# The output products of a four-layer decoder: which of them stand before, between and after the last 128 recurrence steps

## The chip, the cores and the metric

One core of a Trainium2 chip runs the whole program. The metric is the device time of one execution in microseconds (us); the kernel before takes 1422.95 us (median of 3 runs, 1422.67 to 1423.09).

## The reference

Four layers run over a batch of 4 sequences of 512 rows of 256 float32 numbers: a Mamba-2 block with cross-attention, two more cross-attentions, and a fourth layer that ends in a nonlinear recurrence. Only the end of the fourth layer is touched here:

```python
xn = _layernorm(x, g2, beta2)
U = (xn @ W_in.T + b_in) @ Bmat                    # 64 numbers per row
def step(s, u_t):
    s = jax.nn.silu(s @ A.T) + u_t
    return (s, s)
_, states = jax.lax.scan(step, zeros((4, 64)), U.transpose(1, 0, 2))
x = residual + jnp.einsum('tbs,sh->bth', states, Cmat)
return x + (program_probs.mean(axis=1) @ W_prog.T + b_prog)[:, None, :]
```

Each of the 512 steps needs the state before it, for all four batches at once. The output is the state times a 64x256 matrix, plus a row for each batch, plus the residual.

## The kernel before

The 512 rows are cut into four parts of 128 rows (`NCH = 4`, `P = 128`). The kernel goes through 160 groups of attention heads (`NQ`, the loop over `Q`), part by part. The recurrence of a part needs `U` of that part for all batches, so the steps of parts 0 to 2 are woven into the attention of the next part. The last part has nothing after it: its 128 steps run alone, at the very end ("lone steps": TensorE L2005 to L2011, ScalarE L1027 to L1029). A lone step is four small float32 matmul instructions on a 64x4 state (two column groups of 32, each in two passes), then one Silu on ScalarE, and each waits for the other (`e_z`, `e_r`).

An output product (16 in all, number `i = 4*part + batch`) multiplies 128 states of one batch with `cm` (68x256: the 64 rows of Cmat and four rows for the batches' own rows, which the states' rows 64 to 67 pick out). Its stationary operand is `SS[:, c*P:(c+1)*P, b]`: `SS` lies as time by batch, so the 128 columns of one batch stand four elements apart. Each float32 product is two passes, each a weight load and a matmul. VectorE adds the product to the residual in `RES`, and SyncE sends the row block out.

The order on each engine is written out by hand. `at_point` and `Chains` walk over points `f` (6 for each head group on TensorE, 7 on ScalarE); a chain is the rest of the layer for one batch: normalising sums (`rdT`), output projection (`wo`), transpose of the normalised rows (`tp`), first product with `win3` (`q`), second product with `bmat3` (`u_u`), whose copy on ScalarE (L945) makes `U`. At the last 18 points of TensorE stand the chains of batches 2 and 3 of part 3. `EARLY_OUT` (L265) says behind which point each of the products 0 to 11 is issued: 0 and 1 at 3, 2 at 4, 3 and 4 at 8, 5 and 6 at 10, 7 and 8 at 12, 9 and 10 at 15, 11 at 18. `PRELOAD_AT` (point 14) puts A times U of the last part into the bank of the lone steps for three batches (L1881); `last_preload(1)` (L1885) adds the fourth batch after its `U` is there, and then the lone steps begin. The attention's last transposes and its last `values` product (L1960) stand between points 0 and 2. On ScalarE the table of Silu is loaded by a small activation (L1022) ahead of the last chains.

After the last lone step VectorE makes the states of the whole part (L1516), TensorE does the four products of part 3 (L2015), VectorE adds them one by one (L1520), and four transfers go out (L536).

Of the kernel before, what the change touches and what calls it, by code (L numbers as in the profile page):

```python
# [12 lines left out]
ALU = mybir.AluOpType  # L13
ACT = mybir.ActivationFunctionType
# [3 lines left out]
NB = 4  # L18
# [243 lines left out]
    return {name[2:]: at for name, at in step.items() if name.startswith("n_")}  # L262


EARLY_OUT = {POINTS["PE"] * NQ + at: outs for at, outs in {3: (0, 1), 4: (2,), 8: (3, 4), 10: (5, 6), 12: (7, 8), 15: (9, 10), 18: (11,)}.items()}  # L265
PRELOAD_AT = POINTS["PE"] * NQ + 14

# [18 lines left out]
def build(nc, x, ctx_in, probs, maskf, pack, kd, vd, out):  # L286
    with ExitStack() as stack:
        def sb(name, shape, dt=F32):
            return stack.enter_context(nc.sbuf_tensor(name, shape, dt))
# [191 lines left out]
        @block.sync  # L481
        def _(sp):
            def load_ctx(b):
                sp.dma_start(CX[:, b * NCH:(b + 1) * NCH, :], ctx_in[b].rearrange("(k p) d -> p k d", p=P)
                             ).then_inc(sem(f"cin{b}"), 16)

            def load_x(b):
                sp.dma_start(res_by_b[:, :, b, :], x[b].rearrange("(k p) d -> p k d", p=P)).then_inc(sem(f"xin{b}"), 16)

            def load_weights(i, name):  # L490
                sp.dma_start(W[:, CUTS[i]:CUTS[i + 1]], pack[:, CUTS[i]:CUTS[i + 1]]).then_inc(sem(name), 16)

# [8 lines left out]
            sp.dma_start(pb, probs.rearrange("b (k p) s -> p b k s", p=P)).then_inc(sem("pb_in"), 16)  # L501
            for b in range(2, NB):
                load_ctx(b)
                load_x(b)

            for k in range(NT):
                b, kt = divmod(k, NCH)
                sp.wait_ge(sem("c_dve"), k + 1)
                sp.dma_start(kd[b, :, :, kt * P:(kt + 1) * P], KS[k % 2]).then_inc(sem(f"c_st{k % 2}"), 16)
                sp.dma_start(vd[b, :, kt, :], VS[k % 2]).then_inc(sem(f"c_st{k % 2}"), 16)  # L510
                if k == 3:
                    sp.wait_ge(sem("mod_dve"), 6)
                    for i in range(3):
# [23 lines left out]
            sp.wait_ge(sem("o_out"), 16 * NT)  # L537

        @block.gpsimd
        def _(pool):  # L540
# [17 lines left out]
                                        ALU.pow).then_inc(sem("x_rs"), 1)  # L558

            def sum_probs():  # L560
                pool.wait_ge(sem("pb_in"), 16)
# [104 lines left out]
        def _(act):  # L666
# [331 lines left out]
            for Q in range(NQ + 1):  # L998
# [20 lines left out]
                at_point(Q, 6)  # L1019
                if Q == 0:  # L1020
                    picks()
            nc.scalar.activation(warm[:, :], col("b32", 0), ACT.Silu)  # L1022
            for f in chains.after_last():
                chains.at(f)

            act.wait_ge(sem("e_half"), 1)
            for j in range(P):  # L1027
                act.wait_ge(sem("e_z"), j + 1)
# [3 lines left out]
        def _(dve):  # L1032
# [483 lines left out]
            nc.vector.tensor_tensor(SS[0:S3, T - P:, :], R2[0:S3, 1:, :], UT[:, T - P + 1:, :], ALU.add).then_inc(sem("e_half"), 1)  # L1516
            for b in range(NB):
                dve.wait_ge(sem("o_mm"), (NCH - 1) * NB + b + 1)
                row = RES[:, (NCH - 1) * NB + b, :]
                nc.vector.tensor_tensor(row, row, ps[:, b, 0:D], ALU.add).then_inc(sem("o_row"), 1)  # L1520

        @block.tensor
        def _(pe):
# [364 lines left out]
            def early_outs(f):  # L1888
                if f == PRELOAD_AT:
                    last_preload(0)  # L1890
                for i in EARLY_OUT.get(f, ()):
                    c, b = divmod(i, NB)
                    pe.wait_ge(sem("r_ss"), c + 1)
                    if i == 8:
                        pe.wait_ge(sem("u_cv"), NQ)
                    if i == 10:
                        pe.wait_ge(sem("u_out"), NB * NCH - 1)
                    mm(early_out(i), SS[:, c * P:(c + 1) * P, b], cm[:, :], start=True, stop=True).then_inc(sem("o_mm"), 1)

            def state_step(c, j, by_32=False):  # L1900
                n = c * P + j
# [103 lines left out]
            for j in range(P):  # L2005
# [6 lines left out]
            pe.wait_ge(sem("o_row"), (NCH - 1) * NB)  # L2012
            pe.wait_ge(sem("e_half"), 2)
# [89 lines left out]
```

## Time and profile before

| | us |
|---|---|
| median of 3 runs | 1422.95 |
| the profiled execution | 1422.86 |
| its span (first to last instruction) | 1421.2 |
| TensorE matmul busy | 1301.6 (92%) |
| TensorE weight loads busy | 979.1 |
| VectorE busy | 1051.9 |
| ScalarE busy | 1034.3 |
| GpSimd busy | 203.8 |

The span is one profiled execution of the program; the rest of its 1422.86 us lies around it. A busy time is the sum over the whole span, and tells little of the last 90 us, where the change is: there one engine works at a time. Matmul and weight load are separate rows of TensorE (PE and PEld). Microseconds in the views count from the start of the span.

### The profile page before, as it was taken

To read this page: it belongs to the slowest core of one execution; us is meant where nothing else is said; L and a number is where in the kernel's file an instruction comes from. 1 tells how busy PE (TensorE), PEld (TensorE's weight loads), DVE (VectorE), ACT (ScalarE), POOL (GpSimd) and SP (SyncE) were. 2 spreads that over 40 slices of the span, in tenths; PEclk is the share of its full clock that TensorE was granted. 3 is DMA by queue.
4 is the path that set the end of the run, shared out by engine and by line. 5 is a ranking of instruction groups with operands and counts; after the bars stand their busy time and mean duration, and the time that the engine had idled before them with its cause. 6 is when DMAs were issued, how large, how long until landed. Compare 5 with 4: busy or idle time off the path is not lost.

```text
span 1421.2 us, 36574 instructions
## 1 busy us (share of the span) xinstructions
PE 1301.6 (92%) x13656; PEld 979.1 (69%) x13656; DVE 1051.9 (74%) x2340; ACT 1034.3 (73%) x3180; POOL 203.8 (14%) x313
## 2 busy tenths in 40 slices
PE   7999999998999889999989999998899999889855
PEld 6787766666676556778766777776677777667633
DVE  4776777866788888778888877888888788888500
ACT  4556687866787778778777877887787778778532
POOL 2000121110001430000053000005300000350000
PEclk9999999999999999999999999999999999999955
DMA  9222230003121112222111211310112121110100
GB/s 315 79 100 83 79 118 1 1 1 134 47 91 59 35 62 86 61 61 74 48 32 61 91 46 46 91 61 31 61 61 75 46 84 38 62 31 31 46 1 16
DMA packets 69887, 90.47 MB, mean 64 GB/s; under 512 B 5520, under 2 KB 58896, under 8 KB 69328
## 3 DMA queue, kind: packets, MB, share of 16 engines
q1 hardware_dynamic: 69600, 87.87, 19.1%
q8 instruction: 110, 1.80, 0.5%
q14 instruction: 65, 0.53, 0.1%
q0 software_dynamic: 112, 0.26, 0.1%
HBM read 71.33 MB, written 16.78 MB: 62 GB/s over the span
## 4 chain that ended last, share of the span: by engine, by line
PE 75%; DVE 9%; ACT 8%; issue 5%; DMA 1%; SPq 0%; POOL 0%; ACTq 0%; DVEq 0%
PE ps L1530 21%; PE ps L1931 12%; PE ps L1960 10%; PE ps L1544 8%; PE ps L1537 8%; DVE arena L1472 3%; PE ps L2009 3%; PE ps L1914 3%; ACT arena L962 2%; ACT arena L969 2%; PE ps L1612 2%; PE ps L1768 2%; PE ps L1749 2%; ACT R L1029 2%; DVE arena L1128 2%
## 5 line engine op out<-in xcount | busy, mean ns | idle before, releaser
L962 ACT ACTIVATE arena<-ps,nmax 128x512 f32<-128x512 f32 x640 | 435.6, 687 | 4.4 <-DVE nmax L1455 1.7
L1530 PE MATMUL ps<-W,arena 128*128 128x128 f32 x2896 | 426.5, 281 | 8.8 <-ACT arena L962 3.6
L1530 PEld LDWEIGHTS ps<-W,arena 128*128 128x128 f32 x2896 | 319.6, 143 | 143.2 <-issue 110.5
L969 ACT COPY arena<-ps 128x512 f32<-128x512 f32 x320 | 187.4, 586 | 157.3 <-PE ps L1530 154.1
L1449 DVE TENSOR_REDUCE nmax<-ps 128x1 f32<-128x512 f32 x320 | 208.5, 685 | 87.5 <-PE ps L1931 51.3
L1472 DVE COPY arena<-ps 128x512 f32<-128x512 f32 x320 | 213.5, 687 | 31.1 <-PE ps L1530 21.9
L1960 PE MATMUL ps<-arena 128*32 128x128 f32 x5120 | 172.9, 276 | 36.7 <-ACT arena L969 36.0
L1931 PE MATMUL ps<-W,arena 32*128 32x512 f32 x1280 | 182.5, 637 | 18.2 <-DVE arena L1472 14.3
L1455 DVE TENSOR_REDUCE nmax<-ps 128x2 f32<-128x1024 f32 x160 | 193.8, 1211 | 0.3
L1960 PEld LDWEIGHTS ps<-arena 128*32 128x32 f32 x5120 | 130.0, 109 | 68.0 <-ACT arena L969 64.2
L552 POOL TENSOR_TENSOR st<-st,W 128x1 f32<-128x1 f32 x80 | 44.4, 555 | 831.9 <-DVE st L1059 824.2
L962 ACT ACTIVATION_READ_ACCUMULATOR arena<-ps,nmax 128x1 f32 x640 | 130.5, 204 | 0.0
L1914 PEld LDWEIGHTS ps<-R,at 128*128 128x128 f32 x612 | 92.4, 190 | 34.7 <-DVE R L1434 23.9
L1914 PE MATMUL ps<-R,at 128*128 128x4 f32 x612 | 95.6, 227 | 3.3 <-DVE R L1434 3.0
L1537 PE MATMUL ps<-arena,W 128*128 128x128 f32 x704 | 97.2, 280 | 0.9 <-ACT arena L767 0.7
L954 ACT ACTIVATE th<-ps 64x4 f32<-64x4 f32 x384 | 64.3, 167 | 45.6 <-PE ps L1914 39.4
L1434 DVE SCALAR_TENSOR_TENSOR R<-th,ps 64x4 f32<-64x4 f32 x384 | 56.4, 147 | 51.2 <-ACT th L954 46.7
L1544 PE MATMUL ps<-W,arena 128*128 128x256 f32 x352 | 93.0, 386 | 1.3 <-ACT arena L862 0.7
L1537 PEld LDWEIGHTS ps<-arena,W 128*128 128x128 f32 x704 | 86.0, 191 | 5.2 <-issue 3.2
L1931 PEld LDWEIGHTS ps<-W,arena 32*128 32x128 f32 x1280 | 52.6, 183 | 36.2 <-issue 20.9
L1544 PEld LDWEIGHTS ps<-W,arena 128*128 128x128 f32 x352 | 60.6, 191 | 9.7 <-issue 3.3
L1544 PE MATMUL ps<-W 128*128 128x256 f32 (+1 forms) x320 | 66.5, 358 | 0.0
(254 smaller groups left out, 1693.7 us busy)
## 6 DMA issues: line engine op xcount, KB each, us to landing
W<-keys SPq DMA_DIRECT2D x48, 512.0 KB, 3.6
arena<-values SPq DMA_DIRECT2D x48, 512.0 KB, 5.0
keys<-W SPq DMA_DIRECT2D x16, 448.0 KB, 3.0
values<-W SPq DMA_DIRECT2D x16, 448.0 KB, 3.6
W<-keys SPq DMA_DIRECT2D x16, 256.0 KB, 2.8
arena<-values SPq DMA_DIRECT2D x16, 256.0 KB, 3.3
W<-in_pack SPq DMA_DIRECT2D x1, 3180.0 KB, 10.0
CX<-in_ctx SPq DMA_DIRECT2D x4, 512.0 KB, 12.0
```

The source lines that it names most:

```text
L954: nc.scalar.activation(th3[:, :], psR[0:S3, NB * j:NB * (j + 1)], ACT.Tanh, scale=0.5).then_inc(sem("r_th"), 1)
L962: nc.scalar.activation(Pr[:, a, :], ps[:, a, :], ACT.Exp, bias=nmax[:, u % 32:u % 32 + 1], accum_out=den[:, u % 32:u % 32 + 1]).then_inc(s ...
L969: nc.scalar.copy(PT[:, (4 * Q + a) % 8, :, :].rearrange("p k n -> p (k n)"), psT).then_inc(sem("u_ev_act"), 1)
L1449: nc.vector.tensor_reduce(nmax[:, u % 32:u % 32 + 1], ps[:, a, :], AX, ALU.max, negate=True).then_inc(sem("u_mx"), 1)
L1455: nc.vector.tensor_reduce(nmax[:, u % 32:u % 32 + 2], ps[:, 2:4, :], AX, ALU.max, negate=True).then_inc(sem("u_mx"), 1)
L1472: nc.vector.tensor_copy(PT[:, (4 * Q + a) % 8, :, :].rearrange("p k n -> p (k n)"), ps[:, a, :]).then_inc(sem("u_ev_dve"), 1)
L1530: ins = nc.tensor.transpose(dst[:, k * P:(k + 1) * P], src[:, k * P:(k + 1) * P], ident)
L1537: ins = mm(dst[:, g * P:(g + 1) * P], w(wname, KD)[:, kk, g * P:(g + 1) * P], src[:, kk, :], start=kk == 0, stop=kk == KD - 1)
L1544: ins = mm(dst, src[:, kk, :], w(wname, parts)[:, kk, at_col:at_col + n], start=kk == 0, stop=kk == parts - 1)
L1914: mm(psR[:, NB * j:NB * (j + 1)], at2[:, :], R2[:, j, :], start=False, stop=True, skip_group_check=True).then_inc(sem("r_z"), 1)
L1931: ins = mm(ps[:, g, :], qT[b][rows, q, :], Ks[G % 4][rows, l.key_group(q), :], start=True, stop=l is not L0)
L1960: ins = mm(psT[32 * g:32 * g + 32, 0:P], Vs[G % 4][:, kt, first:first + 32], PT[:, (4 * Q + g) % 8, kt, :], start=kt == 0, stop=kt == NCH - 1)
```

## The change

Products 0 to 7 stay ahead of the lone steps, at other points and in other banks. Products 8 to 11 are issued between lone steps, each in two halves of 128 columns: the first half behind step 6, then one every 8 steps (`LATE_AT`, the last behind step 62). Of part 3, the first 96 rows of each batch are four products, also in halves, behind steps 99, 102, ... 120 (`FULL_AT`). The last 32 rows of all four batches are gathered into one 128-column stationary operand (`last_SS`, stored batch by batch without gaps) and are one product after the last step; the residual rows for it are copied by four transfers into `ends` beforehand. The load of the Silu table moves behind one more chain item. The preload moves from point 14 to 12.

```diff
-EARLY_OUT = {... {3: (0, 1), 4: (2,), 8: (3, 4), 10: (5, 6), 12: (7, 8), 15: (9, 10), 18: (11,)} ...}
-PRELOAD_AT = POINTS["PE"] * NQ + 14
+EARLY_OUT = {... {0: (0,), 1: (1,), 5: (2,), 8: (3, 4, 5), 15: (6,), 17: (7,)} ...}
+PRELOAD_AT = POINTS["PE"] * NQ + 12
+ENDS = P // NB
+LATE_AT = {6 + 8 * n: (8 + n // 2, n % 2) for n in range(8)}
+FULL_AT = {P - ENDS + 3 + 3 * n: (n // 2, n % 2) for n in range(8)}
+SILU_AT = POINTS["ACT"] * NQ + 9
...
-            at = (ps[:, i // 2, :] if i < 8 else psT if i < 10 else psX[0])
+            at = (ps[:, 2, :], ps[:, 3, :], ps[:, 0, :], ps[:, 1, :], psT, psX[0])[i // 2]
...
+        ends, last_SS = nrm[0], nrm[1][:, 0:P]
...  SyncE
+            sp.wait_ge(sem("u_out"), NCH * NB)
+            for b in range(NB):
+                sp.dma_start(ends[b * ENDS:(b + 1) * ENDS, :], RES[P - ENDS:, (NCH - 1) * NB + b, :]).then_inc(sem("side_in"), 16)
...
-                sp.dma_start(out[b, T - P:, :], RES[:, (NCH - 1) * NB + b, :]).then_inc(sem("o_out"), 16)
+                sp.dma_start(out[b, T - P:T - ENDS, :], RES[0:P - ENDS, (NCH - 1) * NB + b, :]).then_inc(sem("o_out"), 16)
+            sp.wait_ge(sem("o_row"), NCH * NB + 1)
+            sp.dma_start(... out[:, T - ENDS:, :], ends).then_inc(sem("o_out"), 16)
...  ScalarE
-            nc.scalar.activation(warm[:, :], col("b32", 0), ACT.Silu)
             for f in chains.after_last():
                 chains.at(f)
+                if f == SILU_AT:
+                    nc.scalar.activation(warm[:, :], col("b32", 0), ACT.Silu)
+            nc.scalar.copy(last_SS[S3:S3 + NB, :]..., w("eyeb")... broadcast).then_inc(sem("picks"), 1)
...  VectorE
-            dve.wait_ge(sem("e_r"), P)
-            nc.vector.tensor_tensor(SS[0:S3, T - P:, :], R2[0:S3, 1:, :], UT[:, T - P + 1:, :], ALU.add)
+            n = P - ENDS
+            dve.wait_ge(sem("e_r"), n)
+            nc.vector.tensor_tensor(SS[0:S3, T - P:T - ENDS, :], R2[0:S3, 1:n + 1, :], UT[:, T - P + 1:T - ENDS + 1, :], ALU.add)
...
+            dve.wait_ge(sem("e_r"), P)
+            nc.vector.tensor_tensor(last_SS[0:S3, :].rearrange("p (b t) -> p t b", b=NB), R2[0:S3, n + 1:, :],
+                                    UT[:, T - ENDS + 1:, :], ALU.add).then_inc(sem("e_half"), 1)
+            dve.wait_ge(sem("side_in"), 16 * (1 + NB))
+            dve.wait_ge(sem("o_mm"), NCH * NB + 1)
+            nc.vector.tensor_tensor(ends, ends, psT[:, 0:D], ALU.add).then_inc(sem("o_row"), 1)
...  TensorE
+            def full_out(b, half):
+                n = P - ENDS
+                if b == 0 and half == 0:
+                    pe.wait_ge(sem("o_row"), (NCH - 1) * NB)
+                    pe.wait_ge(sem("e_half"), 2)
+                ins = mm(ps[0:n, b, half * P:(half + 1) * P], SS[:, T - P:T - ENDS, b], cm[:, half * P:(half + 1) * P], ...)
+                if half:
+                    ins.then_inc(sem("o_mm"), 1)
+            def late_out(i, half):
+                c, b = divmod(i, NB)
+                if half == 0:
+                    pe.wait_ge(sem("r_ss"), c + 1)
+                    pe.wait_ge(sem("u_cv" if i < 10 else "u_out"), NQ if i < 10 else NB * NCH)
+                ins = mm(early_out(i)[:, half * P:(half + 1) * P], SS[:, c * P:(c + 1) * P, b], cm[:, half * P:(half + 1) * P], ...)
+                if half:
+                    ins.then_inc(sem("o_mm"), 1)
...  in the loop of the lone steps, behind step j
+                if j in LATE_AT:
+                    late_out(*LATE_AT[j])
+                if j in FULL_AT:
+                    full_out(*FULL_AT[j])
-            for b in range(NB):
-                mm(ps[:, b, 0:D], SS[:, T - P:, b], cm[:, :], start=True, stop=True).then_inc(sem("o_mm"), 1)
+            pe.wait_ge(sem("picks"), 2)
+            pe.wait_ge(sem("e_half"), 3)
+            mm(psT[:, 0:D], last_SS[0:S3 + NB, :], cm[:, :], start=True, stop=True).then_inc(sem("o_mm"), 1)
```

## Rows read from the trace of the kernel before

**Rows 1.** The page, part 2: granted TensorE clock in 40 equal slices, in tenths.

```profile
PEclk9999999999999999999999999999999999999955
```

**Rows 2.** Stretches: us, then each engine's busy us (count), clock, DMA.

```profile
1352.00:1413.40 61.40, 31.08 (x458) 21.10 (x456) 0.00 (x0) 19.09 (x114) 0.00 (x0) 0.50 0.01 1
1414.60:1418.50 3.90, 3.77 (x8) 2.56 (x8) 1.26 (x3) 0.00 (x0) 0.00 (x0) 0.50 0.19 66
```

**Rows 3.** Chain that ended last, 1326 to 1346: shares, then start, us, what.

```profile
by line: PE ps L1898 32.6%; PE ps L1530 14.3%; PE ps L1537 9.9%; PE ps L1860 8.7%; ACT arena L969 6.0%; PE ps L1960 5.9%; PE ps L1544 5.7%; PE ps L1881 5.0%; PE ps L2009 3.1%; PE ps L1885 2.9%; issue 2.6%; DVE arena L1393 2.2%; ACT R L1029 
...
1331.48 1.70 PE ps L1898 x6
...
1333.99 1.13 PE ps L1544 x4
1335.12 0.89 PE ps L1537 x8
1336.02 1.97 PE ps L1898 x8
1337.99 0.58 PE ps L1860 x4
1338.57 0.37 PE ps L1530 x2
...
1339.97 1.00 PE ps L1881 x2
1340.97 1.09 PE ps L1537 x8
...
1344.45 0.57 PE ps L1885 x2
```

**Rows 4.** Instructions in order of time, all engines, 1322 to 1345.

```profile
1329.10 0.85 PE L1530 MATMUL ps<-W,arena 128*128 128x128 f32 x6 [0.65 <-ACT arena L969]
...
1330.40 1.08 PE L1960 MATMUL ps<-arena 128*32 128x128 f32 x32 [0.46 <-ACT arena L969]
...
1331.55 0.27 ACT L985 COPY arena<-ps 128x128 f32<-128x128 f32 x1 [1.20 <-PE ps L1960]
1331.83 1.28 ACT L1022 ACT_TABLE_LOAD   x1
...
1333.51 0.42 DVE L1393 TENSOR_TENSOR arena<-arena,ps 128x256 f32<-128x256 f32 x1 [3.16 <-PE ps L1530]
...
1337.26 0.41 DVE L1064 TENSOR_SCALAR arena<-RES,st 128x256 f32<-128x256 f32 x1 [0.74 <-POOL st L552]
...
1338.61 0.39 ACT L945 COPY UT<-ps 64x128 f32<-64x128 f32 x1 [1.93 <-PE ps L1860]
```

**Rows 5.** In order of time: a third lone step, and one 50 us later.

```profile
1345.99 0.14 PEld L2009 LDWEIGHTS ps<-R,W 64*32 64x32 f32 x4 [0.35 <-ACT R L1029]
...
1395.00 0.19 PEld L2009 LDWEIGHTS ps<-R,W 64*32 64x32 f32 x4 [0.35 <-ACT R L1029]
1395.00 0.28 PE L2009 MATMUL ps<-R,W 64*32 64x4 f32 x4 [0.27 <-ACT R L1029]
1395.32 0.17 ACT L1029 ACTIVATE R<-ps 64x4 f32<-64x4 f32 x1 [0.37 <-PE ps L2009]
```

**Rows 6.** In order of time, behind the last step.

```profile
1413.88 0.68 DVE L1516 TENSOR_TENSOR SS<-R,UT 64x512 f32<-64x512 f32 x1 [68.64 <-ACT R L1029]
1414.68 3.08 PEld L2015 LDWEIGHTS ps<-cm,SS 68*128 68x128 f32 x8 [1.13 <-issue]
...
1415.96 0.42 DVE L1520 TENSOR_TENSOR RES<-RES,ps 128x256 f32<-128x256 f32 x1 [1.40 <-PE ps L2015]
...
1418.52 0.42 DVE L1520 TENSOR_TENSOR RES<-RES,ps 128x256 f32<-128x256 f32 x1 [0.43 <-PE ps L2015]
```

**Rows 7.** Weight loads by line, ns min/median/max: L1914 then L1898.

```profile
L1914 PEld LDWEIGHTS ps<-R,at x612: 186/190/192, 592.9 to 1328.2; 128*128 128x128 f32 x153
L1898 PEld LDWEIGHTS ps<-cm,SS x24: 307/329/330, 1331.4 to 1343.8; 68*128 68x128 f32 x24
```

More of the change, by code:

```diff
@@ L262, in ahead @@
     return {name[2:]: at for name, at in step.items() if name.startswith("n_")}
-EARLY_OUT = {POINTS["PE"] * NQ + at: outs for at, outs in {3: (0, 1), 4: (2,), 8: (3, 4), 10: (5, 6), 12: (7, 8), 15: (9, 10), 18: (11,)}.items()}
-PRELOAD_AT = POINTS["PE"] * NQ + 14
+EARLY_OUT = {POINTS["PE"] * NQ + at: outs for at, outs in {0: (0,), 1: (1,), 5: (2,), 8: (3, 4, 5), 15: (6,), 17: (7,)}.items()}
+PRELOAD_AT = POINTS["PE"] * NQ + 12
[3 more added lines that the diff above has]
+SILU_AT = POINTS["ACT"] * NQ + 9
 class Chain:
@@ L500, in _ @@
             load_x(1)
-            sp.dma_start(pb, probs.rearrange("b (k p) s -> p b k s", p=P)).then_inc(sem("pb_in"), 16)
+            sp.dma_start(pb, probs.rearrange("b (k p) s -> p b k s", p=P)).then_inc(sem("side_in"), 16)
             for b in range(2, NB):
@@ L535, in _ @@
                 sp.wait_ge(sem("o_row"), (NCH - 1) * NB + b + 1)
-                sp.dma_start(out[b, T - P:, :], RES[:, (NCH - 1) * NB + b, :]).then_inc(sem("o_out"), 16)
-            sp.wait_ge(sem("o_out"), 16 * NT)
+                sp.dma_start(out[b, T - P:T - ENDS, :], RES[0:P - ENDS, (NCH - 1) * NB + b, :]).then_inc(sem("o_out"), 16)
+            sp.wait_ge(sem("o_row"), NCH * NB + 1)
+            sp.dma_start(out[:, T - ENDS:, :].rearrange("b t d -> (b t) d") if NB == 1 else out[:, T - ENDS:, :], ends).then_inc(sem("o_out"), 16)
+            sp.wait_ge(sem("o_out"), 16 * (NT + 1))
         @block.gpsimd
@@ L560, in sum_probs @@
             def sum_probs():
-                pool.wait_ge(sem("pb_in"), 16)
+                pool.wait_ge(sem("side_in"), 16)
                 nc.gpsimd.tensor_tensor(pbs, pb[:, :, 0, :], pb[:, :, 1, :], ALU.add).then_inc(sem("mod_pb"), 1)
@@ L1021, in _ @@
                     picks()
-            nc.scalar.activation(warm[:, :], col("b32", 0), ACT.Silu)
             for f in chains.after_last():
                 chains.at(f)
+                if f == SILU_AT:
+                    nc.scalar.activation(warm[:, :], col("b32", 0), ACT.Silu)
+            nc.scalar.copy(last_SS[S3:S3 + NB, :].rearrange("p (b t) -> p b t", b=NB),
+                           w("eyeb")[S3:S3 + NB, :].unsqueeze(2).to_broadcast([NB, NB, ENDS])).then_inc(sem("picks"), 1)
             act.wait_ge(sem("e_half"), 1)
@@ L1514, in _ @@
                 nc.vector.tensor_tensor(RES[:, i, :], RES[:, i, :], early_out(i), ALU.add).then_inc(sem("o_row"), 1)
-            dve.wait_ge(sem("e_r"), P)
-            nc.vector.tensor_tensor(SS[0:S3, T - P:, :], R2[0:S3, 1:, :], UT[:, T - P + 1:, :], ALU.add).then_inc(sem("e_half"), 1)
+            n = P - ENDS
+            dve.wait_ge(sem("e_r"), n)
+            nc.vector.tensor_tensor(SS[0:S3, T - P:T - ENDS, :], R2[0:S3, 1:n + 1, :], UT[:, T - P + 1:T - ENDS + 1, :],
+                                    ALU.add).then_inc(sem("e_half"), 1)
             for b in range(NB):
                 dve.wait_ge(sem("o_mm"), (NCH - 1) * NB + b + 1)
-                row = RES[:, (NCH - 1) * NB + b, :]
-                nc.vector.tensor_tensor(row, row, ps[:, b, 0:D], ALU.add).then_inc(sem("o_row"), 1)
+                row = RES[0:n, (NCH - 1) * NB + b, :]
+                nc.vector.tensor_tensor(row, row, ps[0:n, b, 0:D], ALU.add).then_inc(sem("o_row"), 1)
+            dve.wait_ge(sem("e_r"), P)
[4 more added lines that the diff above has]
+            nc.vector.tensor_tensor(ends, ends, psT[:, 0:D], ALU.add).then_inc(sem("o_row"), 1)
         @block.tensor
@@ L1893, in early_outs @@
                     pe.wait_ge(sem("r_ss"), c + 1)
[L1894 to L1897, printed above, removed]
+                    if i == 0:
+                        pe.wait_ge(sem("u_exp"), 4 * NQ)
+                    if i == 4:
+                        pe.wait_ge(sem("u_ev_dve"), 2 * NQ)
                     mm(early_out(i), SS[:, c * P:(c + 1) * P, b], cm[:, :], start=True, stop=True).then_inc(sem("o_mm"), 1)
+            def full_out(b, half):
[3 more added lines that the diff above has]
+                    pe.wait_ge(sem("e_half"), 2)
+                ins = mm(ps[0:n, b, half * P:(half + 1) * P], SS[:, T - P:T - ENDS, b], cm[:, half * P:(half + 1) * P],
+                         start=True, stop=True)
+                if half:
[5 more added lines that the diff above has]
+                    pe.wait_ge(sem("u_cv" if i < 10 else "u_out"), NQ if i < 10 else NB * NCH)
+                ins = mm(early_out(i)[:, half * P:(half + 1) * P], SS[:, c * P:(c + 1) * P, b], cm[:, half * P:(half + 1) * P],
+                         start=True, stop=True)
+                if half:
+                    ins.then_inc(sem("o_mm"), 1)
             def state_step(c, j, by_32=False):
@@ L2011, in _ @@
                 ins.then_inc(sem("e_z"), 1)
-            pe.wait_ge(sem("o_row"), (NCH - 1) * NB)
-            pe.wait_ge(sem("e_half"), 2)
-            for b in range(NB):
-                mm(ps[:, b, 0:D], SS[:, T - P:, b], cm[:, :], start=True, stop=True).then_inc(sem("o_mm"), 1)
+                if j in LATE_AT:
[5 more added lines that the diff above has]
+            mm(psT[:, 0:D], last_SS[0:S3 + NB, :], cm[:, :], start=True, stop=True).then_inc(sem("o_mm"), 1)
 def kernel(**inputs):
```

## The prediction, made before the changed kernel ran

> **What bounds the kernel now.** I read the page's slices first: TensorE's granted clock is full for 38 of 40 slices and half (1.2 of 2.4 GHz) in the last two [rows 1]. The change touches nothing before about 1328 us, so I then read three stretches in order of time.
>
> The first is the chain of waits from the attention's last matmuls to the first lone step, 1331.48 to 1345.02 us, 13.54 us. Nearly all of it is TensorE, one item behind the other, at full clock, and its largest item are the output products: 32.6% of 20 us, 6.52 us for 12 products, 0.54 us each [rows 3]. Just before it TensorE has two holes, 0.65 and 0.46 us, where it waits for ScalarE to empty a bank [rows 4]. So here every product off the chain is worth its time.
>
> The second is the lone steps, 1345.02 to 1413.85 us. A step is four weight loads (0.19 us), idle 0.35 us until Silu is back: 0.54 us from step to step; the first five, still at full clock, take 0.14 + 0.35 = 0.49 [rows 5]. Matmuls end 0.28 us after the step's start, ScalarE runs from 0.32 to 0.49. TensorE is busy half of that stretch, and the clock stays at 0.50 [rows 2]. Here latency is the bound, and a product put in is free only as far as it fits into the idle 0.27 us.
>
> The third is what follows the last Silu: 1413.85 us to the span's end, 7.35 us. VectorE builds the states 0.68, the first product is there 1.40 after that, the other three come 0.853 apart ((1418.52 - 1415.96) / 3), the last add takes 0.42, and 2.26 us are left from 1418.94 to 1421.2 for the last transfer [rows 6]. TensorE sets the pace: 0.427 us for a pass of 256 columns at half clock.
>
> **Part 1, ahead of the steps: 3.4 us less.** I lay the new order out with the durations of the old chain.
> - Product 0 waits for the last exponentials, which the transposes behind it wait for too, and fills the first hole (0.54 in 0.65). Product 1 comes after those transposes and fills the second (0.54 in 0.46): I let `values` and all behind it slip by 0.06, to end at 1331.54 [rows 4].
> - The turn of the sums (rdT, 0.23) now stands ahead of product 2. VectorE's multiplication needs it and ScalarE's copy of the values; that copy ended 0.34 after `values` (1331.82), so the multiplication runs 1331.92 to 1332.34 in place of 1333.51 to 1333.93, with product 2 beside it. The output projection starts at 1332.40 in place of 1333.99 and ends at 1333.53 [rows 3, 4].
> - Batch 2's product with win3 (0.89) ends 1334.42, products 3 to 5 (three by 0.52) 1335.97, batch 2's second product (0.58) 1336.55, batch 3's turn (0.37) 1336.92 [rows 3]. That turn needs the normalised rows, which were ready 2.55 us after the projection (1335.12 to 1337.67), so now at 1336.08: in time [rows 4].
> - The preload moves to point 12 and waits for batch 2's U: ScalarE copies it 1336.59 to 1336.98, so the preload runs 1337.05 to 1338.05 (0.1 idle). Batch 3's win3 product ends 1339.1 (1.09), product 6 1339.65; ScalarE's two activations (0.63) let the second product start at 1339.84, end 1340.45; product 7 runs beside the copy of U until 1341.0, the last preload (0.57) until 1341.6 [rows 3, 4].
>
> The first lone step then starts at 1341.6 instead of 1345.02: 3.4 us. The same by terms: products 8 to 11 leave the chain (2.2), 0 and 1 go into holes (1.1), 2 lies beside VectorE's work (0.3 to 0.5), against some 0.3 of slips. Bounds: 2.2 if the holes and the reordering give nothing (below that only if a new wait arises), 3.9 if nothing slips.
>
> The moved Silu table load (1.28 and 0.20 us) now starts when batch 2's two activations end, about 1332.7, and is over by 1334.2, 0.25 us ahead of the next item that ScalarE waits for: nothing. Put 0.25 us later it would delay that item, not yet the chain, since products 3 to 5 cover it. ScalarE's new copy of the four pick rows (4x128; 0.2 to 0.39, as no row shows it and the copy of U is larger) runs beside the last preload, 0.57: nothing. SyncE waits for the last U, then issues four transfers of 32 rows before the rows of products 0 to 7; all queued behind has the whole of the steps to land. VectorE's adds for products 8 to 11 now wait in its queue for late halves; behind them stand only the states of rows 0 to 95, wanted at step 96, when the last half (behind step 62) is long done.
>
> **Part 2, between the steps: 4.8 us more.** Sixteen halves, each two passes of 128 columns: at half clock 0.213 us of matmul a pass, half of the 0.427. The weight loads count as well. The record of one load of SS (128 columns, four elements apart) is 329 ns, of 128 columns side by side 190 [rows 7]. And the eight passes of products 3 to 6 took 1.97 us, 0.246 a pass [rows 3], though the win3 product's passes of 128 columns, 0.111 each, say that 256 columns need only 0.22: there the load is the slower part, 0.246 us. So within a step: loads of the step done at 0.19; first load of the half to 0.44; first pass to 0.65 while the second load runs to 0.69; second pass to 0.90, plus about 0.05 of latency. The next step's load is hidden under the second pass; without the half its first matmul would have started near 0.54 + 0.10 = 0.64. Delay 0.30 us, sixteen times: 4.8 us. The floor is 0.427 of matmul less the idle 0.27, 0.16 each or 2.5; below that only if the clock changes (a rival). The ceiling is that nothing overlaps: 0.28 + 2 x (0.329 + 0.213) = 1.36 against 0.54, 0.8 each or 13. I take 0.30 because the old products do overlap their loads with matmuls. One or two of the early halves may fall at full clock and cost half: 0.1 to 0.3 less, which I take as 0.1. full_out's waits (the first 96 states, 0.5 us of VectorE, asked for 3 steps after they can start) cost nothing.
>
> **Part 3, behind the last step: 3.1 us less.** Three of four products leave: 2.56. The states of 32 rows in place of 128: at least a quarter of 0.68, at most the 0.42 of a 256-element add; I take 0.25, so 0.43 less. The new operand stands side by side, so its first load is some 0.1 shorter (0.190 to 0.329: 0 to 0.14). The add and the 2.26 of the last transfer, the same 128 KB, stay. 3.1, between 2.7 and 3.2.
>
> **The sum.** 1422.86 - 3.4 + 4.7 - 3.1 = 1421.1 us. The profiled execution is 0.09 us below the median of the runs, nothing to correct for.
>
> **A rule weighed.** The Trainium skill, TensorE: Matmul & The Clock Gate, section LDWEIGHTS (loading the stationary operand), gives a load's time as columns divided by 1.2 in ns whatever the rows, an estimate of 107 ns here. The trace has 329 against 190 ns for the same column count, the difference being the stride, and I go by the trace.
>
> **Rivals.**
> - *The halves nearly fit.* If a strided load costs no more than one side by side, the half ends at 0.19 + 0.11 + 2 x 0.213 = 0.73 plus 0.05, 0.14 late: 16 x 0.14 = 2.2, time 1418.6. For it: 111 ns a pass in the win3 product, load and all [rows 3]. Against it: 329 against 190 ns, and 0.246 a pass. 20%. It is what the page of the Trainium skill just named would make of it.
> - *No overlap, slower.* The large product uses all 128 columns of the array and 68 rows, the steps 64 x 32 tiles; if the array has to drain at each change and a strided load doesn't run under a matmul, a half costs more than 6.5 / 16 = 0.41 us, the point from which the change loses. With 0.27 us of drain and load more than in my line, 0.57 each, it is 9.1, time 1425.5; at the ceiling 1429. For it: nothing in the trace has a large product inside a 0.35 us hole. Against: in the attention 128- and 32-column products follow each other at full pace. 12%, half of it beyond 0.2% slower.
> - *The clock comes back.* More work between steps could lift the clock, at least where halves stand every third step. A step at full clock is 0.05 shorter: 1.2 us over the last 25 steps, 6 over all, and a half falls to some 0.15; time 1418.7 for the last steps alone, 1413 for all. For it: the clock fell only when the dense work had ended. Against: with TensorE 51% busy by the records it stayed at 0.50, and so it did through 3.8 us of pure products [rows 2]. The Trainium skill (same page, What's actually happening) says that activity releases the throttle; the trace shows only the fall. 8%.
> - *The head gives only the four products.* A new wait (batch 3's turn, or the preload for U) eats the reordering: 2.2 instead of 3.4, time 1422.3. 12%.
>
> **How the numbers follow.** The forecast, halves at 0.20 to 0.41, has 48%. About 0.2% of 1422.95, 2.85 us, is what a measurement of this kernel can tell from no change: faster is below 1420.1, slower above 1425.8. Faster gets the first rival and most of the third (27%) and the part of the forecast with halves below 0.24 us (9%): 0.36. Slower is half of the second rival: 0.06. The rest, 0.58, is the same. The range reaches from the halves nearly free with a full head, 1417.8, to halves at 0.52, 1424.6.
>
> **What would show it.** Step 0 should start near 1341.6 and the chain ahead hold eight products, two of them in the old holes. Each step with a half should be 0.84 us from start to start instead of 0.54, the others 0.54, and the clock 0.50. From the last Silu to the span's end should be 4.3 us. I am wrong if a half costs under 0.2 or over 0.41 us, if the clock is above 0.50 in the last 30 steps, or if the head is cut by under 3 us.

## The result, and the profile after

The changed kernel takes 1425.13 us (median of 20 runs, 1424.83 to 1427.0) against 1423.07 before (20 runs, 1422.67 to 1423.49). The ratio is 1.0016, with a 95% interval of 1.0009 to 1.0022: 0.16% slower, clear of its own noise though inside the 0.2% that the prediction called "the same", and above its range, which ended at 1424.6. The profiled execution has a span of 1423.5 us against 1421.2.

In order of time, the changed kernel just ahead of the lone steps (start, us, engine, line, operation; in brackets the idle time before it and what ended it). A load is a weight load (PEld), a pass the matmul (PE) that uses it:

```profile
1328.41 0.28 PE L1957 MATMUL ps<-R,at 128*128 128x4 f32 x2
...
1328.67 0.81 PE L1919 MATMUL ps<-cm,SS 68*128 68x256 f32 x2
1329.34 0.84 PE L1551 MATMUL ps<-W,arena 128*128 128x128 f32 x6
1330.02 0.73 PE L1919 MATMUL ps<-cm,SS 68*128 68x256 f32 x2
1330.69 1.08 PE L2003 MATMUL ps<-arena 128*32 128x128 f32 x32
...
1332.72 1.13 PE L1565 MATMUL ps<-W,arena 128*128 128x256 f32 x4
...
1337.39 1.04 PE L1902 MATMUL ps<-UT,W 64*64 64x512 f32 x2 [0.19 <-ACT UT L955]
...
1342.16 0.23 PE L2052 MATMUL ps<-R,W 64*32 64x4 f32 x4
```

This is what was laid out. Products 0 and 1 (L1919) stand in the two holes of [rows 4], which no longer carry an idle time. The output projection (L1565) starts at 1332.72, the preload (L1902) after a wait of 0.19 for batch 2's U. This execution ran 0.24 us late already at the last woven step (L1957 at 1328.41; at 1328.17 before), so stretches are counted from there.

Then a lone step with a half of a product and the bare one behind it, same view:

```profile
1350.11 0.19 PEld L2052 LDWEIGHTS ps<-R,W 64*32 64x32 f32 x4 [0.35 <-ACT R L1042]
1350.11 0.28 PE L2052 MATMUL ps<-R,W 64*32 64x4 f32 x4 [0.27 <-ACT R L1042]
1350.31 0.54 PEld L1938 LDWEIGHTS ps<-cm,SS 68*128 68x128 f32 x2
1350.32 0.83 PE L1938 MATMUL ps<-cm,SS 68*128 68x128 f32 x2
1350.43 0.17 ACT L1042 ACTIVATE R<-ps 64x4 f32<-64x4 f32 x1 [0.37 <-PE ps L2052]
1351.08 0.18 PEld L2052 LDWEIGHTS ps<-R,W 64*32 64x32 f32 x4 [0.22 <-issue]
...
1351.62 0.19 PEld L2052 LDWEIGHTS ps<-R,W 64*32 64x32 f32 x4 [0.35 <-ACT R L1042]
```

Silu was back at 1350.60, but the next step's loads started at 1351.08: 0.97 us after the step before, where a bare step takes 0.54 [rows 5]. The loads start 0.07 us ahead of the end that the profile gives the last pass (1350.32 + 0.83 = 1351.15); ends of matmuls are modelled. The clock is at 0.50, as before [rows 2].

Behind the last step, the changed kernel in order of time:

```profile
1417.21 0.17 ACT L1042 ACTIVATE R<-ps 64x4 f32<-64x4 f32 x1 [0.37 <-PE ps L2052]
1417.41 0.37 DVE L1537 TENSOR_TENSOR arena<-R,UT 64x128 f32<-64x128 f32 x1 [3.23 <-ACT R L1042]
1417.89 0.50 PEld L2061 LDWEIGHTS ps<-cm,arena 68*128 68x128 f32 x2 [0.82 <-issue]
...
1419.22 0.42 DVE L1541 TENSOR_TENSOR arena<-arena,ps 128x256 f32<-128x256 f32 x1 [1.44 <-PE ps L2061]
1419.67 0.70 SPq L546 DMA_DIRECT2D out<-arena  x1
```

The one add ends 2.26 us after the last Silu (5.09 before, [rows 6]). But then 3.86 us pass until the span ends, 2.26 before. Stretches of that time, with clock, DMA share and GB/s last, first the changed kernel and then the kernel before, where the last two of its four transfers fall in the stretch:

```profile
1421.00:1422.50 1.50, 0.00 (x0) 0.00 (x0) 0.00 (x0) 0.00 (x0) 0.00 (x0) 0.50 0.26 74
```

```profile
1419.00:1420.50 1.50, 0.00 (x0) 0.00 (x0) 0.00 (x0) 0.00 (x0) 0.00 (x0) 0.50 0.49 167
```

The one large transfer moves at half the pace of the earlier ones: a quarter of the DMA engines is busy. By the packets in the trace its 128 packets of 1 KB run from 1420.97 to 1422.75 us, 1.78 us, mostly four or five at a time; the last transfer of the kernel before, also 128 KB, runs from 1419.80 to 1420.31, 0.51 us, up to 19 at a time.

Every kernel of this study divides into the same three stretches: from the last woven step to the start of the first Silu, the 128 lone steps (start of the first Silu to end of the last), and from there to the span's end. In us:

| kernel | ahead | lone steps | behind | time |
|---|---|---|---|---|
| before | 17.11 | 68.57 | 7.35 | 1423.07 |
| changed | 14.08 | 74.89 | 6.12 | 1425.13 |
| difference | -3.03 | +6.32 | -1.23 | +2.06 |

The three differences add up to the difference of the medians, as closely as the view allows: it gives the span to 0.1 us, and with the ends unrounded the last difference is -1.29 and the sum 2.00. The change wins 4.3 us at both ends and pays 6.3 in the middle.

One thing differs from execution to execution: how many of the first steps still run at full clock, 0.49 us from Silu to Silu instead of 0.54. There is one in the changed kernel's profile, four in the one before, six in the last experiment's. Each is worth 0.05 us, so up to 0.25 us between two profiles need not come from the edit.

### The profile page after: what moved, and what is told of

It reads as the page before. It is cut to its first block, busy times and chain, and to the rows that moved or that the text cites. A ratio compares the mean times of both kernels' runs of the same rounds, so it can differ in the third digit from the quotient of the medians.

```text
span 1423.5 us, 36624 instructions
## 1 busy us (share of the span) xinstructions
PE 1308.5 (92%) x13674; PEld 984.1 (69%) x13674; DVE 1052.5 (74%) x2342; ACT 1034.5 (73%) x3181; POOL 203.8 (14%) x313
## 3 DMA queue, kind: packets, MB, share of 16 engines
HBM read 71.33 MB, written 16.78 MB: 62 GB/s over the span
## 4 chain that ended last, share of the span: by engine, by line
PE 76%; DVE 9%; ACT 8%; issue 6%; DMA 0%; POOL 0%; ACTq 0%; SPq 0%; DVEq 0%; POOLq 0%
PE ps L1551 21%; PE ps L1974 12%; PE ps L2003 9%; PE ps L1558 8%; PE ps L1565 8%; DVE arena L1485 3%; ACT arena L972 3%; PE ps L2052 3%; PE ps L1957 3%; PE ps L1633 2%; ACT arena L979 2%; PE ps L1789 2%; PE ps L1770 2%; DVE arena L1141 2%; ACT R L1042 1%
## 5 line engine op out<-in xcount | busy, mean ns | idle before, releaser
L1957 PEld LDWEIGHTS ps<-R,at 128*128 128x128 f32 x612 | 92.5, 190 | 34.7 <-DVE R L1447 23.9
L1957 PE MATMUL ps<-R,at 128*128 128x4 f32 x612 | 95.6, 227 | 3.3 <-DVE R L1447 3.0
L1565 PE MATMUL ps<-W,arena 128*128 128x256 f32 x352 | 93.0, 386 | 0.7 <-ACT arena L872 0.7
L1565 PEld LDWEIGHTS ps<-W,arena 128*128 128x128 f32 x352 | 60.6, 191 | 9.2 <-issue 3.3
L1565 PE MATMUL ps<-W 128*128 128x256 f32 (+1 forms) x320 | 66.5, 358 | 0.0
```

Of the source, the lines that this page charges most:

```text
L1565: ins = mm(dst, src[:, kk, :], w(wname, parts)[:, kk, at_col:at_col + n], start=kk == 0, stop=kk == parts - 1)
L1957: mm(psR[:, NB * j:NB * (j + 1)], at2[:, :], R2[:, j, :], start=False, stop=True, skip_group_check=True).then_inc(sem("r_z"), 1)
```

## The experiments

Each was timed beside the kernel before on the same chip; the medians of before were 1422.98 to 1423.11. All are edits of the changed kernel, except the one that says otherwise. The letters A to G name the theories in the expectations.

**The last transfer.** Is it slow for how it is divided, or because it is alone? First in four transfers:

```diff
-            sp.dma_start(... out[:, T - ENDS:, :], ends).then_inc(sem("o_out"), 16)
+            for b in range(NB):
+                sp.dma_start(out[b, T - ENDS:, :], ends[b * ENDS:(b + 1) * ENDS, :]).then_inc(sem("o_out"), 16)
```

> The last rows leave in four transfers of 32 rows instead of one whose outermost dimension is the four batches. In the changed kernel 3.86 us pass from the last add to the span's end, against 2.26 before, and the DMA share is 0.27 at 96 GB/s while it runs. Theory A (the one transfer runs on 4 of the 16 DMA engines because its outer dimension is 4): the share rises above 0.5, each of the four uses all 16, and 3.86 falls to about 2.5 to 3.2 (four issues, one behind the other, some 0.33 us each, against a transfer that is 1 us shorter); the time falls by 0.7 to 1.4 us. Rival (a lone last transfer is slow because no transfer before it has woken the queue, or because it starts at other rows): the share stays near 0.27 and the time does not fall.

1424.52 us; from the add to the span's end 3.27 us instead of 3.86. Both gains are just under what was expected, and the DMA share did not rise above 0.5: it is 0.28 from 1420 to 1422 us. By the packets each transfer is a burst with up to 14 packets at a time, but the bursts start 0.46 us apart. The issues are the price: four take 1.71 us on SyncE. So this run alone does not decide for theory A. Then as one transfer with time as the outer dimension (the four pick rows are ordered the same way):

```diff
-                sp.dma_start(ends[b * ENDS:(b + 1) * ENDS, :], RES[P - ENDS:, ...])
+                sp.dma_start(ends[b::NB, :], RES[P - ENDS:, ...])
-            sp.dma_start(... out[:, T - ENDS:, :], ends)
+            sp.dma_start(out[:, T - ENDS:, :].rearrange("b t d -> t b d"), ends)
-            nc.vector.tensor_tensor(last_SS[0:S3, :].rearrange("p (b t) -> p t b", b=NB), ...)
+            nc.vector.tensor_tensor(last_SS[0:S3, :].rearrange("p (t b) -> p t b", b=NB), ...)
```

> The last product's 128 rows are ordered time by batch instead of batch by time (last_SS, the pick rows, the residual rows in ends), so the one last transfer has 32 as its outermost dimension instead of 4; all else as in the changed kernel. Theory A (only 4 of 16 DMA engines carry the transfer whose outer dimension is 4): the stretch from the last add to the span's end falls from 3.86 to about 2.3 us, as before the change, the DMA share while it runs from 0.27 to over 0.5, and the time by 1.4 to 1.6 us. Four transfers gave 3.27, since their issues stand one behind the other. Rival (a lone last transfer is slower than the last of four): it stays above 3.2 us.

1423.75 us, 1.38 below the changed kernel; add to span's end 2.57 us, where 2.3 was expected; the stretch behind the steps 4.75 us. The same bytes, in a stretch of time:

```profile
1420.50:1421.30 0.80, 0.00 (x0) 0.00 (x0) 0.00 (x0) 0.00 (x0) 0.00 (x0) 0.50 0.49 164
```

All 128 KB fall into this stretch; the packets themselves run from 1420.73 to 1421.26, 0.53 us, up to 19 at a time, where the changed kernel's took 1.78. Theory A stands: the packets of a lone transfer are as fast as those of the last of four when its outer dimension is 32 instead of 4. The 0.3 us that still separate 2.57 from 2.26 are in the issue, first the kernel before, then this one:

```profile
1418.97 0.33 SPq L536 DMA_DIRECT2D out<-RES  x1
```

```profile
1419.46 0.62 SPq L546 DMA_DIRECT2D out<-arena  x1
```

The merged transfer, whose side in HBM has the batch as a dimension of its own, takes SyncE 0.62 us to issue (0.70 in the changed kernel) instead of 0.33. The Trainium skill (DMA: Bandwidth & Descriptors, section Why a DMA increments its semaphore by 16 and not by 1) says that a transfer is divided over the largest number of engines up to 16 that divides the outermost dimension of both sides; for 4 batches against 128 rows that is 4, and the trace agrees, with a share of 0.26.

**Whole products instead of halves.**

```diff
-LATE_AT = {6 + 8 * n: (8 + n // 2, n % 2) for n in range(8)}
-FULL_AT = {P - ENDS + 3 + 3 * n: (n // 2, n % 2) for n in range(8)}
+LATE_AT = {14 + 16 * n: 8 + n for n in range(NB)}      # each with all 256 columns of cm
+FULL_AT = {P - ENDS + 6 + 6 * n: n for n in range(NB)}
```

> The eight products between lone steps are issued whole (256 columns, behind every 16th and every 6th step) and not in halves; all else as in the changed kernel, where a step with a half of 128 rows takes 0.97 us instead of 0.54, with a half of 96 rows 0.89. Theory B (what a product costs between steps is two weight loads and passes one behind the other, and the next step's loads cannot start under the last pass; at 0.427 us a pass of 256 columns the second load is hidden): a step with a whole product of 128 rows takes 0.21 + 0.25 + 0.43 + 0.43 + 0.1 = 1.42, 0.88 more than a bare one, as two halves do (0.86); 96 rows 1.36. The time stays within 0.5 us. Rival (each insertion has a fixed price of its own, some 0.2 to 0.3 us, for changing between a large and a small tile): eight fewer insertions save 1.6 to 2.4 us.

1425.42 us. A step with a whole product takes 1.37 (128 rows) or 1.32 us (96 rows), 0.83 and 0.78 more than bare, two halves 0.86 and 0.69. There is no fixed price of 0.2 us or more for an insertion. The lone steps take 75.16 us; the other 1.2 us of this profile's longer span lie ahead of 1328 us, where nothing differs.

**States side by side.**

```diff
+            nc.vector.tensor_copy(packed[:, 0, :, :], SS[:, 2 * P:3 * P, :].rearrange("p t b -> p b t"))
...
-                ins = mm(..., SS[:, c * P:(c + 1) * P, b], cm[:, half * P:(half + 1) * P], ...)
+                ins = mm(..., packed[:, 0, b, :], cm[:, half * P:(half + 1) * P], ...)
```

VectorE writes the first 96 rows of part 3 into the same buffer, and their halves read it there.

> VectorE copies the states of products 8 to 11 ahead of the steps into a buffer where one batch's columns stand side by side, and writes the first 96 rows of part 3 there too; the halves read it. Theory C (my prediction's: the load is slow because the columns stand four elements apart, 329 against 190 ns): two loads of a half get shorter by 0.1 to 0.14 each, a step with a half falls from 0.97 to about 0.75 (96 rows: 0.89 to 0.72), and the time by 3 to 3.5 us. Rival (at half clock a load of 128 columns takes its 300 ns wherever it reads, as the last product's load from a buffer without gaps does, 285 to 333 ns): a step with a half stays above 0.9 and the time within 0.7 us.

1424.63 us, lone steps 74.33: 0.56 us less, not 3, and 0.14 of it are three more early steps at full clock. In order of time:

```profile
1349.87 0.50 PEld L1943 LDWEIGHTS ps<-cm,arena 68*128 68x128 f32 x2
1349.88 0.79 PE L1943 MATMUL ps<-cm,arena 68*128 68x128 f32 x2
1349.99 0.17 ACT L1043 ACTIVATE R<-ps 64x4 f32<-64x4 f32 x1 [0.37 <-PE ps L2057]
1350.60 0.19 PEld L2057 LDWEIGHTS ps<-R,W 64*32 64x32 f32 x4 [0.23 <-issue]
```

Two loads take 0.50 us instead of 0.54, the step 0.93 instead of 0.97. Theory C falls. The 190 ns of a load without gaps in [rows 7] were read at full clock; at half clock such a load takes 0.29 to 0.33 (with gaps 0.31 to 0.33), and the gaps cost next to nothing.

**Products 8 to 11 in pieces that fit.**

```diff
+LATE_AT = {n: (8 + n // 16, n % 16) for n in range(64)}
...
+                g, q = divmod(piece, 4)
+                rows, cols = slice(32 * g, 32 * g + 32), slice(D // 4 * q, D // 4 * q + D // 4)
+                ins = mm(early_out(i)[rows, cols], SS[:, c * P + 32 * g:c * P + 32 * g + 32, b], cm[:, cols], ...)
```

> Products 8 to 11 in 64 pieces of 32 rows by 64 columns, one behind each of steps 0 to 63, in place of eight halves; the rest as in the changed kernel. Theory B (a step has 0.35 us between its last load and the next step's first; only what lies beyond it costs): a piece is two loads of 32 columns (0.05 each) and two passes of 64 columns (0.107 each), ends near 0.52, and a step with a piece takes 0.54 to 0.60; the stretch of the first 64 steps shortens from 38.0 us to 35 to 38. Rival (a fixed price for each insertion of 0.2 us or more): a step takes 0.75 or more, and the time rises by 10 us or more.

1422.96 us, lone steps 72.76. In order of time:

```profile
1344.97 0.18 PEld L2054 LDWEIGHTS ps<-R,W 64*32 64x32 f32 x4 [0.16 <-ACT R L1042]
1344.97 0.27 PE L2054 MATMUL ps<-R,W 64*32 64x4 f32 x4
1345.17 0.20 PEld L1940 LDWEIGHTS ps<-cm,SS 68*32 68x32 f32 x2
1345.18 0.43 PE L1940 MATMUL ps<-cm,SS 68*32 68x64 f32 x2
1345.29 0.17 ACT L1042 ACTIVATE R<-ps 64x4 f32<-64x4 f32 x1 [0.39 <-PE ps L2054]
1345.53 0.18 PEld L2054 LDWEIGHTS ps<-R,W 64*32 64x32 f32 x4 [0.16 <-ACT R L1042]
```

A step with a piece takes 0.56 us. Eight times the insertions, and 2.1 us less: a product costs 16 x 0.02 = 0.3 us instead of 0.86.

**The order ahead of the steps, alone,** on the kernel before:

```diff
-EARLY_OUT = {... {3: (0, 1), 4: (2,), 8: (3, 4), 10: (5, 6), 12: (7, 8), 15: (9, 10), 18: (11,)} ...}
+EARLY_OUT = {... {0: (0,), 1: (1,), 5: (2,), 8: (3, 4, 5), 12: (6,), 15: (7, 8, 9), 17: (10,), 18: (11,)} ...}
```

(with the changed kernel's banks, preload point and Silu point)

> The kernel before with the change's order of products 0 to 7, its banks, preload point and Silu point; products 7 to 9 behind point 15, 10 behind 17, 11 behind 18; nothing between steps, all of part 3 at the end. From the last woven step (the 128-column matmul at 1328) to the first lone step it was 16.78 us before and 13.75 with the change. Theory D (four products off the chain are 2.0 to 2.2 of these 3.03, the new order 0.9): 15.8 to 15.9 us, time 0.9 lower than before. Rival (the reordering gives all but nothing and the four products 3): within 0.2 us of before.

1421.82 us, 1.16 below before; ahead of the steps 15.85 us, so the order is worth 1.26 and the four products 1.77 of the 3.03. The expectation counted between matmuls, 0.33 us less than the stretch used here (16.78 for 17.11), so by it 15.52, below the 15.8 to 15.9 expected. Theory D had the two parts but not their sizes: it gave the order 0.9 and the four products 2.0 to 2.2.

**Products 8 to 11 ahead of the steps again,** in the changed kernel: `LATE_AT = {}` and the `EARLY_OUT` of the diff above.

> The changed kernel with products 8 to 11 back ahead of the lone steps, at the points of the run beside it; the halves of part 3 and the last product stay. Theory B (eight halves of 128 rows cost 0.43 each between steps, 3.4 us, and the four products 2.1 ahead of them): the time falls by 1.3 us against the changed kernel, to 1423.8, and the lone steps take 71.5 us instead of 74.9. Rival (the products ahead of the steps cost no less than between them): the time stays at 1425.1 or rises.

1423.41 us, 1.7 below the changed kernel. Ahead of the steps 15.85 us (+1.77), lone steps 71.38 (-3.51). Moving the four products between the steps was the change's largest loss.

**Why do the next step's loads start so late?** Products 8 to 11 in pieces of 64 rows by 128 columns, alternately in the array columns of the steps and in the others:

```diff
+LATE_AT = {6 + 4 * n: (8 + n // 4, n % 4) for n in range(16)}
+                g, q = divmod(piece, 2)
+                rows, cols = slice(64 * g, 64 * g + 64), slice(P * q, P * q + P)
```

> Products 8 to 11 in sixteen pieces of 64 rows by 128 columns, behind steps 6, 10, ... 66; even pairs of pieces make rows 0 to 63 and so stand in the array columns 0 to 63 in which the steps stand, odd pairs rows 64 to 127 in columns 64 to 127. Otherwise the changed kernel. Theory E (what my forecast missed: the next step's loads wait for the last pass to end because that pass holds the array columns they load into): a step with a piece takes some 0.80 us in columns 0 to 63 (0.2 + 0.15 + 0.427) and 0.1 to 0.2 less in columns 64 to 127, where the loads go in under the pass. Rival (any load behind a large pass waits, because its weights are still in use or because loads keep their order behind matmuls of the same rows): both sides take the same within 0.02 us.

0.83 us with a piece on either side, in all sixteen. Theory E falls: other array columns don't help. 1426.54 us.

Pieces of 32 rows by 128 columns: `LATE_AT = {2 + 2 * n: (8 + n // 8, n % 8) for n in range(32)}`.

> Products 8 to 11 in 32 pieces of 32 rows by 128 columns, behind steps 2, 4, ... 64. Otherwise the changed kernel. A piece of 64 columns ended its second pass at 0.56 and made the step 0.56. Theory B (next load starts when the last pass ends: 0.20 + first load 0.125 + passes 2 x 0.213): 0.75 to 0.79 us for such a step, 0.23 more than bare, 8 to a product: 1.8 us a product, dearer than two halves (0.86). Rival (a piece costs by its load, and 32 columns load fast, so that the width of the pass matters little): 0.60 or less.

0.77 us with a piece at half clock, 1428.88 us. The next loads start where the last pass ends, whatever the load's size: in this run and the one before it, each time 0.07 us ahead of the end of its record.

Both halves behind one step: `late_out(LATE_AT[j], 0)` and `late_out(LATE_AT[j], 1)` behind steps 14, 30, 46, 62.

> Both halves of each of the products 8 to 11 stand one behind the other behind the same step (14, 30, 46, 62); otherwise the changed kernel. Open is why a step's loads start only when the half's second pass has ended. Theory F (the loads wait because the step's own wait on ScalarE stands ahead of them; without a wait in between a load goes in under a pass): the second half adds only its two passes, 0.43 us, and some gap, so the step takes 1.40 to 1.50. Rival (a load never goes in under a pass of such a tile at half clock): the second half adds 0.21 for a load and its share of the next, 0.7 or more, and the step takes 1.65 to 1.75. Two halves at steps of their own make 0.86 over two bare steps, that is 1.40 for one step.

1425.35 us; in order of time:

```profile
1349.80 1.01 PEld L1938 LDWEIGHTS ps<-cm,SS 68*128 68x128 f32 x4
1349.81 1.30 PE L1938 MATMUL ps<-cm,SS 68*128 68x128 f32 x4
1349.92 0.17 ACT L1042 ACTIVATE R<-ps 64x4 f32<-64x4 f32 x1 [0.37 <-PE ps L2052]
1351.04 0.18 PEld L2052 LDWEIGHTS ps<-R,W 64*32 64x32 f32 x4 [0.22 <-issue]
```

The step, which started at 1349.60, takes 1.44 us: the second half adds 0.47, so its loads do go in under passes. That fits the theory that the step's wait is what holds its loads back, but the tile changes at the same place, and only a small product without a wait tells the two apart:

```diff
                     late_out(*LATE_AT[j])
+                    mm(psX[1][0:32, 0:NB], W[0:S3, a3:a3 + 32], R2[0:S3, j, :], start=True, stop=True)
```

> Behind each half of products 8 to 11 stands one more small product of the step's own shape (64x32 weights, 64x4 moving), on data long there and into an unused bank, with no wait ahead of it; its result is not used. Otherwise the changed kernel. Two explanations of why the next step's loads start only at the end of the half's second pass (0.97 us) are left. Theory F (the wait on ScalarE stands ahead of them): the small product's loads, which wait for nothing, start while the second pass runs, 0.1 us or more before 0.97, and the step takes 1.00 or less. Rival G (the change of tile shape: a load into a 64x32 tile cannot go in while a pass through the 68x128 tile runs): they start at 0.97 where the step's stood, and the step takes 1.05 to 1.10.

1425.97 us; in order of time:

```profile
1350.01 0.54 PEld L1938 LDWEIGHTS ps<-cm,SS 68*128 68x128 f32 x2
...
1350.78 0.12 PEld L2057 LDWEIGHTS ps<-R,W 64*32 64x32 f32 x1 [0.22 <-issue]
```

The small product's load waits for nothing and still starts at 0.97 us of its step; the step takes 1.07 or 1.08. Theory F falls, G stands: behind a pass through the large tile, a load of the small tile starts only when the pass has ended, while a load of the same shape goes in under it. Whether the shape or the shared rows of the array (0 to 63 in all of these tiles) decide, the trace of the kernel before settles:

```profile
1334.96 1.05 PE L1537 MATMUL ps<-arena,W 128*128 128x128 f32 x8
1335.74 1.95 PEld L1898 LDWEIGHTS ps<-cm,SS 68*128 68x128 f32 x8
...
1337.92 0.65 PE L1860 MATMUL ps<-arena,W 128*64 128x128 f32 x4
...
1338.50 0.20 PEld L1530 LDWEIGHTS ps<-W,arena 128*128 128x128 f32 x2 [0.17 <-issue]
```

The load of a 68x128 tile starts 0.27 us before the pass through the 128x128 tile ahead of it ends, as between passes of one shape there. The load of a 128x128 tile behind passes through a 128x64 tile starts 0.07 before their end, though both use all 128 rows. The other way round, all fifteen loads of a 128x64 tile behind a 128x128 pass in that kernel start 0.07 before its end. So a change in the number of columns is enough to hold a load back, and shared rows alone are not. The Trainium skill (TensorE: Matmul & The Clock Gate, section The mechanism) says that a load overlaps a running matmul only when its row group differs. The trace agrees at the change from the large tile to the small one; within a half the rows are shared too and the load did overlap, so there the measurement decides.

**All of it together.** Time by batch, products 8 to 11 and the first 96 rows of part 3 in pieces, the states of rows 0 to 63 made at step 64:

```diff
+LATE_AT = {n: (8 + n // 16, n % 16) for n in range(64)}
+FULL_AT = {**{66 + n: (n // 8, n % 8) for n in range(32)}, **{P - ENDS + 3 + n: (n // 4, 8 + n % 4) for n in range(16)}}
```

> Time by batch as in the run beside it, products 8 to 11 in 64 pieces of 32 rows by 64 columns, and the first 96 rows of part 3 in 48 such pieces (behind steps 66 to 97 and 99 to 114; the states of rows 0 to 63 are made at step 64). A piece lengthened a step by 0.02 us where a half lengthened it by 0.43 or 0.35. Theory B: the lone steps take 68.6 + 112 x 0.02 = 70.8 us instead of 74.9 in the changed kernel, with the last transfer the time is 1425.1 - 4.1 - 1.5 = 1419.5, 3.5 us under the kernel before. Rival (in the pieces of part 3, which write other banks and rows just made by VectorE, waits come up): the time stays above 1421.

1419.64 us (10 runs, 1419.39 to 1419.91), ratio to before 0.9976 with an interval of 0.9967 to 0.9986. Ahead 14.08 and behind 4.77, as in the runs that the edits come from; the lone steps 70.60 for the 70.8 expected, the time 0.1 above the expected 1419.5. It beats both kernels, by 3.3 and 5.5 us.

## Why the prediction was wrong

The forecast was 1421.1 us, 2.0 under the kernel before; it came out 2.1 over it, 0.5 us above the range.

- **Part 1**, 3.4 less: 3.03. The items stood in the order laid out, both holes were filled. The order gave 1.26 alone. Four products were worth 1.77, not 2.2: with them ahead of the steps, three lengthen the chain by 0.47 each and one by 0.57, 1.97 in all, and 0.2 of that had covered ScalarE's activation L948, for which the loads of batch 3's second product now stand idle 0.44 us instead of 0.23. The wait of 0.19 for batch 2's U (L955, above) comes from the earlier preload: it is 0.20 with the four products in place.
- **Part 2**, 4.7 more: 6.32. This is the first step that failed. I gave each half 0.30 us; it was 0.43 with 128 rows and 0.35 with 96. Two items of the working were wrong. "The next step's load is hidden under the second pass" is false: it starts when that pass ends. The trace of before could have told me: I wrote that 128- and 32-column products follow each other at full pace there, but all 115 loads of a 128x128 tile behind a pass through a 128x32 tile start only 0.07 us before its end, and between passes of one shape 0.27. And the first load counted with 0.25, its share in a dense stream; standing alone it is best counted with its whole record, 0.31 us (with modelled ends, the trace doesn't show whether the last part of that belongs to the load or to the end of the pass). With both right the sum is 0.20 + 0.54 (two loads) + 0.213 = 0.95 against 0.97 measured, and 0.20 + 0.43 + 0.213 = 0.84 against 0.89. For the whole product 0.20 + 0.31 + 2 x 0.427 = 1.36 against 1.37. The stride, on which I had put the weight, is 0.04 of the 0.43. Another 0.14 us are three early steps that ran at half clock in this execution: one interval at 0.49 instead of four.
- **Part 3**, 3.1 less: 1.23. This is the larger miss, 1.9 us. "The 2.26 of the last transfer, the same 128 KB, stay" was wrong by 1.60: the transfer kept its bytes and lost its outer dimension, which is 1.27 us in its packets (1.78 for 0.51), and its issue took 0.37 us longer (0.70 for 0.33). I had no rival for it at all. The states of 32 rows took 0.37 instead of 0.25, since they were written with a stride (0.28 when time came first), and the first load wasn't shorter at half clock.
- **The rivals.** None is what happened as a whole. "No overlap, slower" had half of the mechanism, the array that has to finish at each change of tile, and the right point: above 0.41 a half the change loses. It had the size wrong, 0.57 a half, and its other half didn't come: the strided second load did run under the first pass. "The halves nearly fit" had its premise nearly right, the stride costs 0.04 a half, but not what follows from it: the half cost 0.43 and not 0.14. "The head gives only the four products" fails by the 1.26 of the order. The halves averaged 0.39; had both ends given what was forecast, the change would just have won. "The clock comes back" didn't happen: 0.50 with TensorE 61% busy (37.29 of 61.40 us by the stretches of the changed kernel, against 31.08 in [rows 2]). The waits that I had put at nothing (the Silu table, the pick rows, the SyncE queue, the states at step 96) cost nothing.

Against the sum: 1421.1 + 0.4 (part 1) + 1.6 (part 2) + 1.9 (part 3) = 1425.0, for 1425.13 measured. All three misses point the same way; nothing cancelled.

## What to carry to other kernels

Idle time of an engine inside a latency-bound loop is worth only pieces that end before it does: here 32 by 64 pieces cost 0.02 us where halves of the same products cost 0.43 and so no less than the products one behind the other at the end (0.86 between steps, 0.853 behind them). Price an insertion by its first load in full, its passes, and the loads behind it, which do not go in under the last pass when the tile's shape differs. And when transfers are merged, look at the outermost dimension of both sides before counting bytes: 4 instead of 32 took 1.3 us from a gain of 3, and the third dimension in the issue another 0.3.

## What the runs showed of the hardware

- The packets of the same 128 KB to HBM took 0.53 us, up to 19 at a time, with 32 outermost, and 1.78 us, mostly four or five at a time, with 4 outermost. Issuing it took SyncE 0.62 and 0.70 us, a plain transfer of 128 rows 0.33.
- A load of 128 float32 columns without gaps took 190 ns at full clock [rows 7] and 285 to 333 at half clock; four elements apart 307 to 337 over both levels. So a duration read at one clock level isn't the duration at the other, for loads too.
- A load of a 64x32 tile behind a pass through a 68x128 tile starts at the pass's end, with or without a wait ahead of it; between passes of one shape it is hidden (0.47 us for a second half of two passes of 0.213). The same holds between 128x64 and 128x128 tiles, which share all rows, but not from 128x128 to 68x128: there the load starts 0.27 us before the pass ends.
